# Attention pairs: the four deferred softmax-division steps one key tile earlier

### Which function is being tuned?

```python
x = x + attn(layernorm(x))      # x: (16, 2048, 1024) f32, 16 heads of 64
x = x + ffn(layernorm(x))       # 1024 -> 4096 -> 1024, quantized piecewise-linear gelu

# attn
attn = jnp.einsum('bhqd,bhkd->bhqk', q, k) * SCALE
attn = jax.nn.softmax(attn, axis=-1)
out = jnp.einsum('bhqk,bhkd->bhqd', attn, v)
out = transpose(out).reshape(b, n, c)
return out @ w_proj + b_proj
```

### What was edited?

The key tiles at which the four stages are issued go from 6, 8, 10 and 12 to 5, 7, 9 and 11. No instruction is added or removed. The stages after the last pair of a query block are as they were.

```diff
                     emit_st(0, pr == 0)
                     emit_st(1, pr == 0)
                     emit_pv(0)
-                    tmarks = {6: 0, 8: 1, 10: 2, 12: 3}
+                    tmarks = {5: 0, 7: 1, 9: 2, 11: 3}
                     for kt in range(2, NKT):
                         emit_st(kt, False)
                         if kt in tmarks and pending2[0] is not None:
```

### What does the profiler show before the change?

The page is one execution under the profiler, slowest core; times in us unless marked ns, Lnnn a source line. Parts: engine busy times, 40 slices in busy tenths (PEclk is TensorE's granted clock), DMA queues, the critical chain, the costliest instruction groups (busy, mean ns, idle before and its releaser), DMA issues.

```text
span 3911.1 us, 41130 instructions; the slowest of 8 cores (3894.7 to 3911.1 us)
## 1 busy us (share of the span) xinstructions
PE 2633.3 (67%) x10880; PEld 929.8 (24%) x10880; DVE 1968.1 (50%) x2865; ACT 2505.3 (64%) x3102; POOL 664.5 (17%) x1234
## 2 busy tenths in 40 slices
PE   0794757676768976777767244666767676667686
PEld 0341212211113421111111111222222222222232
DVE  2023434444341234343434357676767767676794
ACT  0314838576772186766758069787878777787893
POOL 1000000000001000000000233333333333342340
PEclk9997979899889999888989577788887887888898
DMA  8313010100103100101010654353444444454561
GB/s 176 86 23 98 30 56 30 30 24 15 35 8 82 23 3 15 35 4 45 4 45 4 130 80 65 61 86 55 78 74 72 67 77 69 69 77 70 68 92 50
DMA packets 206879, 215.91 MB, mean 55 GB/s; under 512 B 24000, under 2 KB 167360, under 8 KB 206656
## 3 DMA queue, kind: packets, MB, share of 16 engines
q0 software_dynamic: 169792, 95.82, 19.9%
q1 hardware_dynamic: 36864, 117.46, 9.4%
HBM read 265.90 MB, written 33.55 MB: 77 GB/s over the span
## 4 chain that ended last, share of the span: by engine, by line
PE 30%; ACT 19%; DVEq 12%; DVE 12%; ACTq 10%; issue 8%; DMA 8%; POOL 1%; SPq 0%; POOLq 0%
ACT PTb L646 12%; PE pAT L660 6%; PE pA L442 6%; DMA xstream<-x 6%; PE pA L633 5%; ACTq L1056 5%; ACTq L1021 4%; PE pBT L662 4%; DVEq L983 3%; PE pA L1089 3%; DVE fki L1036 3%; PE pA L479 3%; DVEq L1035 3%; ACT fji L1025 2%; DVEq L1005 2%
## 5 line engine op out<-in xcount | busy, mean ns | idle before, releaser
L646 ACT ACTIVATE PTb<-pA,negB 128x1024 bf16<-128x1024 f32 x1024 | 1103.8, 1112 | 463.5 <-PE pA L636 441.5
L956 PE MATMUL pA<-xn,w1s 128*128 128x512 bf16 x2048 | 613.9, 460 | 455.1 <-ACT ft L970 432.6
L819 POOL DMA_DIRECT2D w1s<-w x1024 | 553.8, 586 | 1044.7 <-PE pA L956 1019.2
L660 PE MATMUL pAT<-PTb,vtm 128*65 128x512 bf16 x1024 | 407.5, 398 | 267.4 <-ACT PTb L646 195.3
L1089 PE MATMUL pA<-w2b,gbuf 128*128 128x512 bf16 x2048 | 477.5, 394 | 91.7 <-ACT gbuf L1057 91.7
L633 PE MATMUL pA<-qfm,kfm 64*128 64x512 bf16 x1024 | 403.6, 403 | 50.0 <-DVEq L734 48.6
L956 PEld LDWEIGHTS pA<-xn,w1s 128*128 128x128 bf16 x2048 | 215.4, 110 | 820.4 <-issue 671.2
L662 PE MATMUL pBT<-PTb,vtm 128*65 128x512 bf16 x1024 | 405.5, 396 | 0.0
L636 PE MATMUL pA<-qfm,kfm 64*128 64x512 bf16 x1024 | 404.0, 404 | 0.0
L602 POOL DMA_DIRECT2D attn<-stgB x64 | 33.5, 523 | 1727.1 <-PE pBT L662 1126.0
L518 DVE COPY uAB<-pAT 65x512 f32<-65x512 f32 x64 | 43.9, 686 | 536.3 <-PE pBT L662 536.3
(11 more groups left out here) (79 smaller groups left out, 3142.7 us busy)
## 6 DMA issues: line engine op xcount, KB each, us to landing
w1s<-w POOLq DMA_DIRECT2D x1024, 64.0 KB, 2.7
xstream<-x SPq DMA_DIRECT2D x96, 512.0 KB, 4.0
x1rd<-x1s SPq DMA_DIRECT2D x64, 512.0 KB, 4.9
x1s<-x1t SPq DMA_DIRECT2D x32, 512.0 KB, 2.9
out<-outt SPq DMA_DIRECT2D x64, 256.0 KB, 2.4
wstr<-wqkv POOLq DMA_DIRECT2D x96, 128.0 KB, 5.4
w2b<-w POOLq DMA_DIRECT2D x32, 256.0 KB, 26.2
attn<-stgB POOLq DMA_DIRECT2D x64, 64.0 KB, 1.9
```

What stands on the lines that cost most here:

```text
L646: sc.activation(PT[:, kt % 2, :], pA[:, off:off + 1024], AF.Exp, bias=negB[:, 0:1], scale=SCALE).then_inc(c_s.sem, 1)
L660: t.matmul(pAT[0:65, :], lhs[:, 2 * pr, :], PT[:, kt % 2, 0:512], start=(kt == 0), stop=(kt == NKT - 1), skip_group_check=True)
L819: gp.dma_start(out=w1s[:, sl, dc, :], in_=w1[dc * 128:(dc + 1) * 128, grp * 256:(grp + 1) * 256]).then_inc(c_lw[sl].sem, 16)
L956: ins = t.matmul(pA[:, hb * 512:(hb + 1) * 512], w1s[:, sl, dc, (hm % 2) * 128:(hm % 2 + 1) * 128], xn2[:, bi % 2, dc, :], start=(dc == 0) ...
```

### How long did it take before?

| | |
|---|---|
| time, median of 2 runs | 3988.92 us (3969.18 to 4008.65) |
| the profiled execution | 3912.68 us |
| its span, slowest of 8 cores | 3911.1 us (all cores 3894.7 to 3911.1) |
| PE matmul busy | 2633.3 us, 67% |
| ACT busy | 2505.3 us, 64% |
| DVE busy | 1968.1 us, 50% |
| exponentials (L646), 1024 | 1103.8 us busy, 463.5 us idle before them |
| mean granted TensorE clock | 0.855 to 0.864 by core |

### What was predicted before the run?

The prediction took the loop between TensorE and ScalarE inside a pair as the bound. It added one net term, +5 us for the moved matmuls, to the time before and forecast 3992 us, range 3957 to 4030.

### What happened to the run time?

The kernel now needs 0.76% less time.

| | before | changed kernel |
|---|---|---|
| time, median | 3986.21 us (3910.46 to 4022.76, 10 runs) | 3942.15 us (3879.74 to 4004.41, 11 runs) |
| span of the profiled execution, slowest core | 3911.1 us | 3879.3 us |
| ratio of undisturbed runs | 1 | 0.9924, 95% interval 0.9908 to 0.994 |
| attention of both sequences, mean of 8 cores | 1576.9 us | 1546.3 us |
| of that at the lower TensorE clock | 305.6 us | 221.4 us |

The ratio leaves out runs in which one die ran slower than the other, which the medians do not. The last three rows are counted over the traces of the profiled executions, from the first exponential of each sequence's attention to the last. The kernel is faster by 0.76%, and the 30.6 us lie in attention.

A forecast was written before the change was run, and what follows sets the result against it.

The forecast's parts named there:

- Inside a pair the loop between TensorE and ScalarE is the bound: In a pair's key-tile loop: two exponentials take 2.12 us, ScalarE then idles 0.16 us, two tiles about 2.28 us.
- No wait for the spreading matmuls goes away and none is added: Before the spreading matmuls: the 69.7 us idle lie at the 8 ends of query blocks, which the change leaves alone.
- What moves is the slot: In TensorE's queue: the matmul leaves idle time after even tiles' scores; after odd ones it delays the product about 0.27 us.
- the 0.27 forecast: After an odd tile's scores: the spreading matmul pushes the product back by about 0.27 us, partly taken up before ScalarE.
- 0.1 us net for each of 112 matmuls: Spreading matmuls of 56 pairs: net delay after slack before ScalarE, 11 us, at the outside 30, perhaps nothing.
- The clock was seen only as a danger: After each pair's start: lower clock lasts four tiles longer, 87 us, giving 4076 us; chance 0.03 for slower by over 2%.
- The term of +5 us: Whole kernel: net slowdown chosen between 11 us and perhaps nothing, as even and odd loops can trade places.

### Why was the prediction wrong?

**The main cause of the gain.** Each pair of heads gets two small matmuls that spread the softmax reciprocals, issued between the scores of one key tile and the product of the tile before. TensorE and ScalarE work the even and the odd tiles as two interleaved loops, each with a step of 2.28 us. In the commoner kind of pair at the full clock the even tiles' products wait for their exponentials (0.35 us of idle time) and the odd tiles' products do not. The kernel before put the small matmuls, after tiles 6 and 10, in front of odd tiles' products. That delayed the odd loop by 0.20 us, and since tile 15 is odd the pair ended 0.19 us late: 19.50 us against 19.31. The change put them in front of even products, into the idle time. Being earlier had nothing to do with it: with the matmuls after tiles 7 and 11, later than before, the kernel took 0.9915 of the time before, and after 8 and 12, 0.9996. With one further matmul after an even tile's scores the changed kernel lost its gain (0.9988), and after an odd tile's it kept it (0.9914).

**The larger part of the gain came through the clock.** TensorE has short stretches at the lower of its two clocks (1.2 GHz, against 2.4) at the start of many pairs, after waits at the end of the one before: 0.61 us for the last exponential and 1.25 us for VectorE's copies in the pair shown. Attention spent 305.6 us a core at the lower clock before and 221.4 after. Scores come 1.53 us apart there and 1.14 at the full clock, so an estimate for the 84.2 us is 84.2 x 0.39 / 1.53 = 21 us.

A count over the pairs gives nearly the same. Of the 448 pairs that have spreading matmuls (56 on each of 8 cores) 215 had a stretch of over 1 us at the lower clock before and 66 after, and such a pair of the second sequence takes about 1.0 us more than the others. That there are fewer of them is worth 20 us a core; pairs of one kind being shorter gives 8, less than 0.19 us times 56, because some pairs at the full clock go in the other order, in which the odd tiles' products wait and the even ones' do not. Call them odd-first; in the second sequence they took 19.6 us in both kernels, and there is no gain in them. The other 2 of the 30.6 us lie between the query blocks. For the extra matmul after an even tile's scores, against the changed kernel, the same count gives 12 and 10 us of the 22.6 that were measured.

Why the clock falls less often is shown in part. In the run with the extra matmul the pairs end later again, and lower-clock stretches come with it: after a clean pair, one at the full clock throughout, the clock fell in 46 of 197 pairs, against 19 of 269 without the extra matmul and 29 of 263 with it after an odd tile's scores. It does not bring all of them back (269.6 us of 305.6). What else of the old places feeds them, and what exactly lets the clock fall, stays open: with the later end the wait before the last product also grows from 0.41 to 0.61 us, while the one before it shrinks from 0.36 to 0.16, and no run separates the two. A longer last wait is not enough by itself: odd-first pairs of the kernel before can end with one of 0.68 us, and the clock fell in the next pair after 5 of 51 clean ones of that order. The change moved the end of the other pairs, and it is after those that the falls became rare, from 57 of 146 to 8 of 237 (odd-first: 11 of 84 in the changed kernel; these counts are over the second to seventh pairs of the blocks and the pair behind each). A shorter wait for the copies was not tried.

The Trainium skill, "TensorE: Matmul & The Clock Gate", section "A second HAM failure mode: psum-queue depth-cycling", tells of a kernel whose short idle times between groups of matmuls made the clock go back and forth. This case agrees in kind: no wait of TensorE in the pair shown was over 1.25 us, and the clock fell.

**The prediction's steps.**

- "Inside a pair the loop between TensorE and ScalarE is the bound", two tiles in 2.28 us: right, and the same in every kernel.
- No wait for the spreading matmuls goes away and none is added: right. The idle time before the spreading matmuls was 69.7 us in both kernels.
- "What moves is the slot": after an even tile's scores the small matmul was taken to be free, after an odd tile's to push the product back. This step failed, and turned the sign. It was read from one pair, whose start ran at the lower clock. There the exponential of tile 2 was alone (1458.17), and the exponentials then went in groups of an odd and the next even tile; idle time lay before the odd products. In most pairs at the full clock (237 of 321 in the changed kernel, 146 of 197 before) they go in groups of an even and the next odd tile, and it lies before the even ones. The reading of that pair was true to its rows, but it was the less common order. A low start alone does not make it: of the pairs with a low stretch before the change about half (97 of 187) were odd-first. The measured cost of the wrong slot, 0.20 us, was near the 0.27 forecast; it had been charged to the new kernel and not to the old.
- "0.1 us net for each of 112 matmuls": the sum is not one per matmul. Two matmuls on even tiles cost 0.19 us a pair, as much as one (only the first or only the second moved: 19.51 and 19.50 us a pair), since the second finds the loops already apart.
- The clock was seen only as a danger, with 87 us if it stayed low for longer. It did move the time most, but the other way, and by 20 us. That a delay of 0.2 us at the end of a pair changes how often the clock falls at the next one's start was no term of the sum.
- 3992 us was forecast, with a range from 3957 to 4030, and 0.94 for within 2%. The term of +5 us on the 3988.92 us before gives 3994, so the sum is 2 us off. The time was 3942.15 us, below the range, and the move of 0.76% was within 2%. The kernel before was itself timed again at 3986.21 us, so the base was not what failed. Of the 44 us between the two medians the ratio makes 30. With that alone the time would have been 3956, just below the range; how far below it came to lie is owed to the scatter of the runs.

### What carries over to other kernels?

Where two engines hand tiles to and fro through two buffers, the even and the odd tiles are loops of their own with separate slack, and a small instruction is free in one of them and not in the other; before moving one, read which product waits, in several rounds and at both clocks, and count how many go in each order. What counts at the end is the loop that the last tile belongs to. A delay too small to matter by itself can also decide how often TensorE's clock falls, so compare the granted clock of the stretch as well as the step.

### What was not expected of the hardware?

The clock's answer to a small delay is strong: with the end of a pair 0.19 us later, of 19.5, the clock fell after 51 of 157 clean pairs, against 19 of 269. And low stretches come in a row: in the kernel before 136 of 227 pairs that followed a pair with one had one too, in the changed kernel 44 of 115. The first pair of each query block always had one; behind the others it was 117 of 163 and 26 of 51. A matmul of one row and 512 columns, 0.40 us in the rows, cost its queue 0.20 us where it had no slack, and nothing where it had 0.35 us.
